# Linear attention: the projections are copied out of PSUM by ScalarE, in a new order of TensorE, with the first batch begun one stage earlier

## The chip, the cores and the metric

The kernel runs on one core of a Trainium2 chip. The metric is the device time of one execution in microseconds (us), the median of several runs. Before the change three runs took 798.65, 802.92 and 803.46 us, median 802.92. The profiled execution is a further one: it took 798.25 us, of which its instructions span 796.3 us. All times on the time axis below count from the start of that span.

## The reference

Four blocks follow one another on x (8 batches, 256 tokens, 256 features), each as a gated residual: masked cross attention of 8 heads on the context (stage A), attention with 4 of 16 heads chosen by a router per batch (stage B), linear attention on the context (stage C), and a mixture of 8 experts whose tokens are chosen by a Sinkhorn iteration (stage E). The change concerns stage C and its seam to stage B. Stage C is, for each batch, with h the layer norm of x and ctx the context:

```python
qh = split_heads(layernorm(h @ wq, gamma, beta))      # 16 heads of depth 16
kh = split_heads(layernorm(ctx @ wk, gamma, beta))
vh = split_heads(layernorm(ctx @ wv, gamma, beta)) * em
q_prime = relu(qh) + 1e-6
k_prime = (relu(kh) + 1e-6) * em
kv  = einsum('bhnd,bhne->bhde', k_prime, vh)
z   = 1 / (einsum('bhnd,bhd->bhn', q_prime, k_prime.sum(-2)) + 1e-6)
att = einsum('bhnd,bhde,bhn->bhne', q_prime, kv, z)
x   = x + tanh(g) * layernorm(att @ dense_w + dense_b, gamma, beta)
```

All is computed in float32.

## The kernel before

The five engines have a program each, written out by hand, and meet by semaphores. Everything stays on the chip from the first loads to the output. The tokens of a batch are two tiles of 128 rows. There is no planner: the order of the calls on an engine is the order of its queue, and `need(engine, semaphore, value)` is a wait in that queue.

Stage B runs over 16 pairs of heads (two per batch). Stage C runs in turns. Turn i of each engine works on three batches: i + 2 (context transposes, query and key/value projection), i + 1 (query transposes, keys, values, keys by values) and i (numerators, division, output projection), and VectorE also closes batch i - 1 (output norm, and the statistics and norm of the tokens for stage E).

The key/value projection of a batch (`project_kv`, L1081 to L1089) is eight matmuls into PSUM banks 2 and 3. ScalarE squares them for the norm (`squares_kv`, L854), GpSimd forms the reciprocal deviation (`rstd`, L390 to L405), ScalarE scales the values from PSUM (`masked_values`, L838) and VectorE forms the keys from PSUM (`keys`, L575 to L588). The next projection may overwrite the banks only when both have read them: it waits for `c_kp` and `c_vm`. The query projection goes into bank 1 and is normed from there by ScalarE (`norm_q`, L823). Query transposes and output projection share bank 4, context and attention transposes bank 0, and the transposes of h use bank 6 together with the numerators.

TensorE's order in a turn (L1163 to L1186) is: numerators(i), context transposes(i + 2), query projection(i + 2), query transposes(i + 1), attention transposes(i), key/value projection(i + 2), gate logits in the last two turns, keys by values(i + 1), output projection(i), transposes of h(i - 1). VectorE's (L656 to L672): division(i), output norm(i - 1), keys(i + 1), token statistics(i - 1), the add of 1e-6 to the queries(i + 1) (`queries`, L590), own sums(i + 1), token norm(i - 1), output statistics(i). The first context transposes of the stage come behind stage B's last transposes of h (L1058, L1188). ScalarE begins the stage only when the last output of stage B's attention is there (L901). GpSimd forms some constant rows of stage C (L369 to L388) after its last scaling of stage B.

The stage's tiles lie in an arena that starts again at offset 0 (L213), so they overlap those of stage B.

Of the kernel before, what the change touches and what calls it, by code (L numbers as in the profile page):

```python
# [10 lines left out]
ALU = mybir.AluOpType  # L11
# [57 lines left out]
def build(nc, io):  # L69
# [5 lines left out]
    with ExitStack() as ctx:  # L75
# [137 lines left out]
        taken[0] = 0  # L213
        ctxT = carve([P, ND, S])
        unused_sq = carve([P, 6, D])
        ss_c = sb("ss_c", [P, 6])
        var_c = sb("var_c", [P, 6])
        rstd_c = sb("rstd_c", [P, 6])
        v_scale = sb("v_scale", [P, NT])
# [77 lines left out]
        c_cT_ps = sem("c_cT_ps"); c_cT = sem("c_cT"); c_q_ps = sem("c_q_ps"); c_kv_ps = sem("c_kv_ps")  # L297
        c_qss = sem("c_qss"); c_kvss = sem("c_kvss"); c_rq = sem("c_rq"); c_rkv = sem("c_rkv")
# [12 lines left out]
        def pool_late(pool, ch, token_rstd, out_rstd_a):  # L311
# [40 lines left out]

            def run():
# [12 lines left out]
                token_rstd(2 * B - 2)  # L366


                pool.wait_ge(c_w_in, 16 * C_LOADS)  # L369
                for r in range(2):  # L370
                    ch.step(pool_.tensor_scalar(gated_rows[:, r, :], norm_rows[:, r, :], gates[:, 1:2], 1.0, ALU.mult,
                                                ALU.mult))
                ch.step(pool_.tensor_tensor(em_pair[:, :, 0], em[:, :], em[:, :], ALU.mult))
                ch.step(pool_.tensor_copy(em_pair[:, :, 1], em[:, :]))
                ch.wait()
                pool.wait_ge(b_oT, PAIR_N)

                for r in range(2):
                    ch.step(pool_.tensor_tensor(block_rows[:, r, :, :],
                                                norm_rows[:, r, :].rearrange("p (k n) -> p k n", n=P),  # L380
                                                head_block[:, :].unsqueeze(1).broadcast_to([P, ND, P]), ALU.mult))
                ch.step(pool_.tensor_tensor(half_mask[:, :], head_cols[:, 0:HP_C // 2], head_cols[:, HP_C // 2:], ALU.add))
                ch.wait()

                for r in range(2):
                    last = pool_.tensor_tensor(half_rows[:, r, :, :], block_rows[:, r, :, 0:DH], block_rows[:, r, :, DH:],
                                               ALU.add)
                last.then_inc(c_const, 1)  # L388

                def rstd(done, ready, b, cut):  # L390
                    need(pool, done, b + 1)
                    if b:
                        need(pool, c_qn, b)
                        need(pool, c_vm, b)
                        need(pool, c_kp, b)
                    ch.step(pool_.tensor_scalar(var_c[:, cut], ss_c[:, cut], 1.0 / D, 1e-6, ALU.mult, ALU.add))
                    ch.wait()
                    n = cut.stop - cut.start
                    ins = pool_.tensor_tensor(rstd_c[:, cut], var_c[:, cut], half[:, 0:n], ALU.pow)
                    if cut.stop == 6:  # L400
                        ch.step(ins)
                        ch.wait()
                        ins = pool_.tensor_tensor(v_scale[:, :], rstd_c[:, 4:6], em_pair[:, NT * b:NT * b + NT, 0],
                                                  ALU.mult)
                    ins.then_inc(ready, 1)  # L405
# [17 lines left out]
                def turn(i, first=True, second=True, third=True, past=True):  # L423
                    if second:
                        mask_columns(i + 1)
                    if third:
                        add_beta(i)
                    if first:
                        rstd(c_qss, c_rq, i + 2, slice(0, 2))
                    if past:  # L430
                        token_rstd(2 * B + i - 1)
                    if first:
                        rstd(c_kvss, c_rkv, i + 2, slice(2, 6))
                    if third:
                        out_rstd(i)

                turn(-2, second=False, third=False, past=False)
                token_rstd(2 * B - 1)
                turn(-1, third=False, past=False)
                turn(0, past=False)  # L440
                for i in range(1, B - 2):
                    turn(i)
                turn(B - 2, first=False)
                turn(B - 1, first=False, second=False)
# [5 lines left out]
        def dve_late(dve, ch, token_stats, token_norm, out_stats_a, out_norm_a):  # L450
# [77 lines left out]
            def run():  # L528
# [60 lines left out]

                def queries(b):  # L590

                    need(dve, c_relu, b + 1)
                    dve_.tensor_scalar(qpT_c[:, :, :], qpT_c[:, :, :], 1e-6, None, ALU.add).then_inc(c_qp, 1)
# [62 lines left out]
                def turn(i, first=True, second=True, third=True, past=True):  # L656
                    if third:
                        divide(i)
                    if past:
                        out_norm(i - 1)  # L660
                    if second:
                        keys(i + 1)
                    if past:
                        ch.wait()
                        token_stats(i - 1)
                    if second:
                        queries(i + 1)
                        own_sums(i + 1)
                    if past:
                        token_norm(i - 1, 2 * B + i - 1, h_all[:, NT * (i - 1):NT * i, :])  # L670
                    if third:
                        out_stats(i)  # L672

                token_norm(B - 1, 2 * B - 1)
                turn(-1, third=False, past=False)
                turn(0, past=False)
                for i in range(1, B - 2):
                    turn(i)
                turn(B - 2, first=False)
                turn(B - 1, first=False, second=False)  # L680


# [93 lines left out]
        def act_late(act, copy_hT):  # L776
# [29 lines left out]

            def run():
                for n in range(PAIR_N):
# [9 lines left out]
                    elif b >= 2:  # L818
                        copy_hT(b - 2, B + b - 2, 1)
                    copy_pT(n)  # L820
                copy_hT(B - 2, 2 * B - 2, 4)

                def norm_q(b):  # L823

                    need(act, c_rq, b + 1)
                    need(act, c_qT_ps, b)
                    for t in range(NT):
                        last = act_.activation(qn_c[:, t, :], banks[1][:, D * t:D * t + D], ACT.Copy,
                                               scale=rstd_c[:, t:t + 1])
                    last.then_inc(c_qn, 1)  # L830

# [1170 lines left out]
```

## Time and profile before

| | |
|---|---|
| runs | 798.65, 802.92, 803.46 us; median 802.92 |
| profiled execution | 798.25 us, span 796.3 us, granted clock 0.938 of full speed on the mean |
| TensorE | 690.1 us busy (87%) |
| VectorE | 481.5 us busy (60%) |
| ScalarE | 354.7 us busy (45%) |
| GpSimd | 341.5 us busy (43%) |
| chain that ended last | TensorE 79%, VectorE 10%, issue 4%, ScalarE 2%, GpSimd 2%, DMA 1% |
| DMA | 16.79 MB, mostly in the first three of 40 slices |

PE is TensorE's matmul, PEld its weight load, DVE is VectorE, ACT ScalarE, POOL GpSimd, SP the engine that issues most DMAs. Busy shares are means over stages with different limits. L1087 is line 1087 of the kernel. The name arena stands for many tiles cut from one buffer, bank for all PSUM banks. A float32 matmul of the program is two instructions in the trace, so the eight rows of a query projection are four matmuls of the program.

### The profile page before, as it was taken

The numbers are of one execution on the slowest core, as the hardware profiler recorded it, in microseconds if no ns is written. First come the engines' busy times: TensorE is split into PE (matmuls) and PEld (weight loads), VectorE is DVE, ScalarE is ACT, GpSimd is POOL, SyncE is SP. The second block draws the span as 40 slices with busy tenths as digits, with TensorE's granted clock in tenths as the row PEclk, the third lists the DMA queues.
The fourth block names the chain that finished last, engine by engine and source line by source line (L and its number), as shares of the span: only waits on it lengthen the run. The fifth ranks groups of instructions, "written<-read, shape, count | busy, mean of one in ns | idle before, by whom it ended". The sixth has DMA issues, their size and how long they took to land.

```text
span 796.3 us, 11372 instructions
## 1 busy us (share of the span) xinstructions
PE 690.1 (87%) x3536; PEld 435.6 (55%) x3536; DVE 481.5 (60%) x1330; ACT 354.7 (45%) x934; POOL 341.5 (43%) x600
## 2 busy tenths in 40 slices
PE   1989999999999999999988999986877678732798
PEld 1445555555555555555556777764544446631577
DVE  2456576675756757657586566662466656546933
ACT  1366555566555664656454455543534332000122
POOL 4646465474655746537355465634233232100000
PEclk9999999999999999999999999998999987555799
DMA  8810000000000000000000000030000000000003
GB/s 275 280 44 1 1 0 1 1 1 2 1 1 0 1 2 1 1 2 0 1 1 1 2 1 2 1 106 1 1 1 0 1 1 0 1 0 0 0 1 106
DMA packets 17802, 16.79 MB, mean 21 GB/s; under 512 B 4049, under 2 KB 16849, under 8 KB 17745
## 3 DMA queue, kind: packets, MB, share of 16 engines
q1 hardware_dynamic: 16736, 15.55, 6.1%
q8 instruction: 29, 0.48, 0.2%
q10 hardware_dynamic: 1008, 0.53, 0.2%
q14 instruction: 29, 0.23, 0.1%
HBM read 13.99 MB, written 2.10 MB: 20 GB/s over the span
## 4 chain that ended last, share of the span: by engine, by line
PE 79%; DVE 10%; issue 4%; ACT 2%; POOL 2%; DMA 1%; POOLq 0%; SPq 0%; DVEq 0%; ACTq 0%
PE bank L1795 17%; PE bank L1856 8%; PE bank L1882 7%; PE bank L1864 7%; PE bank L1087 5%; PE bank L1891 4%; PE bank L961 3%; PE bank L1843 3%; PE bank L1150 2%; PE bank L987 2%; PE bank L1237 2%; PE bank L1012 2%; PE bank L1272 2%; PE bank L1246 2%; PE bank L972 2%
## 5 line engine op out<-in xcount | busy, mean ns | idle before, releaser
L1795 PE MATMUL bank<-arena 128*128 128x512 f32 x256 | 124.6, 611 | 3.8 <-ACT arena L1649 2.6
L1379 POOL TENSOR_TENSOR rnorm<-sumsq,half 128x8 f32<-128x8 f32 x48 | 80.0, 1668 | 4.0
L1795 PEld LDWEIGHTS bank<-arena 128*128 128x128 f32 x256 | 44.4, 192 | 54.7 <-issue 48.2
L1384 POOL TENSOR_SCALAR probs<-probs,recip_a 128x512 f32<-128x512 f32 x64 | 44.7, 706 | 68.3 <-DVE recip_a L1522 66.9
L1856 PE MATMUL bank<-arena 64*128 64x512 f32 x256 | 72.3, 641 | 1.9 <-ACT arena L1665 1.0
L1384 POOL TENSOR_SCALAR scores<-scores,recip_a 128x512 f32<-128x512 f32 x64 | 43.9, 693 | 62.8 <-DVE recip_a L1522 60.7
L1683 ACT ACTIVATE scores<-scores,negmax 128x512 f32<-128x512 f32 x64 | 45.7, 714 | 55.4 <-DVE negmax L1515 55.4
L1683 ACT ACTIVATE probs<-probs,negmax 128x512 f32<-128x512 f32 x64 | 45.8, 721 | 54.4 <-DVE negmax L1515 54.4
L1882 PE MATMUL bank<-probsT,arena 128*64 128x256 f32 x512 | 62.3, 385 | 1.8 <-ACT hT_all L1673 1.1
L1515 DVE CUSTOM_DVE_ANT_0 scores<-bank,mask_row 128x512 f32<-128x512 f32 x64 | 41.5, 685 | 31.3 <-PE bank L1856 18.9
L1504 DVE TENSOR_TENSOR arena<-bank,rnorm 128x512 f32<-128x512 f32 x48 | 33.1, 690 | 38.1 <-POOL rnorm L1379 36.3
L1527 DVE COPY probsT<-bank 128x512 f32<-128x512 f32 x64 | 43.9, 685 | 18.8 <-PE bank L1864 17.7
L349 POOL TENSOR_SCALAR probs<-probs,recip_b 128x256 f32<-128x256 f32 x64 | 33.0, 527 | 46.3 <-DVE recip_b L512 46.3
L1515 DVE CUSTOM_DVE_ANT_0 probs<-bank,mask_row 128x512 f32<-128x512 f32 x64 | 41.4, 685 | 18.6 <-PE bank L1856 18.5
L1689 ACT ACTIVATE probsT<-bank 128x512 f32<-128x512 f32 x64 | 37.9, 592 | 32.5 <-PE bank L1864 32.5
L1087 PE MATMUL bank<-w_c,arena 128*128 128x512 f32 x64 | 37.7, 742 | 16.7 <-issue 16.7
L1882 PEld LDWEIGHTS bank<-probsT,arena 128*64 128x64 f32 x512 | 34.3, 136 | 31.1 <-DVE probsT L1527 9.4
L1673 ACT ACTIVATE hT_all<-bank 128x256 f32<-128x256 f32 x48 | 16.5, 380 | 56.3 <-PE bank L1789 56.3
L1499 DVE TENSOR_REDUCE sumsq<-arena 128x8 f32<-128x512 f32 x48 | 32.6, 680 | 12.8 <-ACT arena L1655 12.8
L790 ACT ACTIVATE probs<-bank,negmax_b 128x256 f32<-128x256 f32 x64 | 29.4, 472 | 23.5 <-DVE negmax_b L507 23.5
L1655 ACT ACTIVATE arena<-bank 128x512 f32<-128x512 f32 x48 | 28.2, 588 | 21.2 <-PE bank L1795 20.6
L1864 PEld LDWEIGHTS bank<-ident,probs 128*128 128x128 f32 x256 | 28.8, 141 | 14.2 <-issue 9.0
(215 smaller groups left out, 1464.2 us busy)
## 6 DMA issues: line engine op xcount, KB each, us to landing
head_tab<-in_head_weights SPq DMA_DIRECT2D x1, 3072.0 KB
c_all<-in_ctx SPq DMA_DIRECT2D x4, 512.0 KB, 10.4
x_all<-in_x SPq DMA_DIRECT2D x4, 512.0 KB, 10.9
head_tab<-in_L_ffn_experts SPq DMA_DIRECT2D x1, 2048.0 KB, 8.4
out<-x_all SPq DMA_DIRECT2D x8, 256.0 KB, 2.1
arena<-in_L_xattn_Wkv SPq DMA_DIRECT2D x2, 512.0 KB, 10.1
h_all<-in_L_xattn_Wq SPq DMA_DIRECT2D x1, 512.0 KB, 11.0
h_all<-in_L_xattn_Wo SPq DMA_DIRECT2D x1, 512.0 KB, 14.4
```

The source lines that it names most:

```text
L1087: last = pe_.matmul(banks[2 + t][:, :], ctxT[:, k, P * t:P * t + P], w_c[:, 1:3, k, :], start=k == 0, stop=k == ND - 1)
L1379: pool_.tensor_tensor(rnorm[:, i, :], sumsq[:, i, :], half[:, 0:HA], ALU.pow).then_inc(a_rn, 1)
L1384: pool_.tensor_scalar(tile, tile, recip_a[:, at:at + 1], 1.0, ALU.mult, ALU.mult).then_inc(a_sc, 1)
L1504: dve_.tensor_tensor(heads(normed[:, i % 2, :]), heads(banks[kq_bank(b, i)][:, :]), across(rnorm[:, i, :], DH), ALU.mult).then_inc(a_kn, 1)
L1515: dve_.tensor_tensor_reduce(out=prob_ring[g % 2][:, jj, :], in0=banks[2 + jj][:, :], in1=mask_row[:, :], scale=-8.0, scalar=3e38, op0=ALU. ...
L1527: dve_.tensor_copy(queries_of(probsT[:, 0, :], g % NT), banks[4][:, :].rearrange("p (k n) -> p k n", n=P)) .then_inc(a_pT[0], 1)
L1683: act_.activation(tile, tile, ACT.Exp, bias=negmax[:, at:at + 1], scale=-1.0, accum_out=rowsum[:, at:at + 1]).then_inc(a_ex, 1)
L1689: act_.activation(queries_of(probsT[:, 1, :], g % NT), banks[5][:, :].rearrange("p (k n) -> p k n", n=P), ACT.Copy).then_inc(a_pT[1], 1)
L1795: last = pe_.matmul(banks[bank][:, :], xT_a[:, k, P * t:P * t + P], w[:, k, :], start=k == 0, stop=k == ND - 1)
L1856: last = pe_.matmul(banks[2 + jj][:, :], qT_a[rows, b % 2, p, P * qt:P * qt + P], kT_a[rows, b % 2, p, :], start=True, stop=True)
L1864: last = pe_.transpose(banks[4 + jj][:, P * kt:P * kt + P], prob_ring[g % 2][:, jj, P * kt:P * kt + P], ident[:, :])
L1882: last = pe_.matmul(banks[6][DH * jj:DH * jj + DH, 0:S], v_a[:, b % 2, kt, at:at + DH], probsT[:, jj, S * kt:S * kt + S], start=kt == 0, s ...
```

## The change

- **Copies out of PSUM.** `project_kv(b, t)` is now called for each half (one bank). ScalarE's `take_kv(b, t)` squares a half and copies it into a new SBUF tile `kv_c`, two deep. `keys` and `masked_values` read `kv_c`. A projection half waits for `c_kv`, the copy of the batch before. The statistics `ss_c`, `rstd_c`, `v_scale` and the context transposes `ctxT` are two deep too.
- **The add of 1e-6 to the queries** goes from VectorE to GpSimd.
- **New orders.** TensorE's turn is changed as shown; the transposes of h move to bank 0, one turn later; the context transposes run three batches ahead. The copies of ScalarE and the small work of GpSimd follow the new order; ScalarE's norm of the queries moves one batch ahead.
- **Begin in stage B.** In the last pair of stage B TensorE does context transposes and query projection of batch 0 ahead of the probability transposes, and the two halves of the projection around the last values; the context transposes of batch 1 follow the last output projection. The tiles no longer overlap those of stage B. GpSimd's constant rows are formed in pairs 5, 7 and 9 of stage B.

```diff
-        taken[0] = 0
-        ctxT = carve([P, ND, S])
+        ctxT = carve([P, 2, ND, S])
+        kv_c = carve([P, 2, NT, 2 * D])
...
# GpSimd, stage B's loop and the turn
-                token_rstd(2 * B - 2)
-                pool.wait_ge(c_w_in, 16 * C_LOADS)
...
+                    if n == 5:
+                        gate_rows()
+                    if n == 7:
+                        cut_rows()
+                    if n == 9:
+                        fold_rows()
...
+                def queries(b):
+                    need(pool, c_relu, b + 1)
+                    pool_.tensor_scalar(qpT_c[:, :, :], qpT_c[:, :, :], 1e-6, 1.0, ALU.add, ALU.mult).then_inc(c_qp, 1)
...
+                def turn(i):
+                    if i >= 1:
+                        out_rstd(i - 1)
+                    if i + 1 < B:
+                        rstd_kv(i + 1)
+                        mask_columns(i + 1)
+                        if i == -1:
+                            token_rstd(2 * B - 1)
+                        queries(i + 1)
+                    if i >= 0:
+                        add_beta(i)
+                    if i + 2 < B:
+                        rstd_q(i + 2)
+                    if i >= 1:
                         token_rstd(2 * B + i - 1)
...
# VectorE, keys
-                    need(dve, c_kvss, b + 1)
-                    need(dve, c_vm, b + 1)
+                    need(dve, c_kv, NT * b + NT)
                     need(dve, c_sum_ps, b)
                     for t in range(NT):
-                        ch.step(dve_.scalar_tensor_tensor(kp_c[:, t, :], banks[2 + t][:, 0:D], rstd_c[:, 2 + t:3 + t],
-                                                          norm_rows[:, 0, :], ALU.mult, ALU.mult))
+                        ch.step(dve_.scalar_tensor_tensor(kp_c[:, t, :], kv_c[:, b % 2, t, 0:D],
+                                                          rstd_c[:, b % 2, 2 + t:3 + t], norm_rows[:, 0, :], ALU.mult,
+                                                          ALU.mult))
...
# ScalarE
+            def take_kv(b, t):
+
+                need(act, c_kv_ps, NT * b + t + 1)
+                need(act, c_rkv, b - 1)
+                need(act, c_kp, b - 1)
+                need(act, c_vm, b - 1)
+                for w in range(2):
+                    at = 2 + NT * w + t
+                    last = act_.activation(unused_sq[:, at, :], banks[2 + t][:, D * w:D * w + D], ACT.Square,
+                                           accum_out=ss_c[:, b % 2, at:at + 1])
+                if t == NT - 1:
+                    last.then_inc(c_kvss, 1)
+                act_.activation(kv_c[:, b % 2, t, :], banks[2 + t][:, :], ACT.Copy).then_inc(c_kv, 1)
...
+            def turn(i):
+                if i == 0:
+                    copy_hT(B - 1, 2 * B - 1, 0)
+                if i >= 2:
+                    copy_hT(i - 2, 2 * B + i - 2, 0)
+                if i + 1 < B:
+                    relu(i + 1)
+                    masked_values(i + 1)
+                if i + 2 < B:
+                    squares_q(i + 2)
+                if i >= 0:
+                    copy_attT(i)
+                if i + 2 < B:
+                    take_kv(i + 2, 0)
+                    norm_q(i + 2)
+                if i + 3 < B:
+                    copy_ctxT(i + 3)
+                if i + 2 < B:
+                    take_kv(i + 2, 1)
...
# TensorE
+            def project_kv(b, t):
+                need(pe, c_cT, b + 1)
+                if b:
+                    need(pe, c_kv, NT * (b - 1) + t + 1)
+                else:
+                    need(pe, b_ex, 2 * PAIR_N)
...
+            def turn(i, logits=()):
+                if i >= 0:
+                    numerators(i)
+                if i == 0:
+                    need(pe, c_cT, 3)
+                    transposes_h(2 * B - 1, 0)
+                if i >= 2:
+                    need(pe, c_cT, min(i + 3, B))
+                    need(pe, c_aT, i)
+                    transposes_h(2 * B + i - 2, 0, h_all[:, NT * (i - 2):NT * (i - 1), :])
+                if i + 1 < B:
+                    transposes_q(i + 1)
+                if i + 2 < B:
+                    project_q(i + 2)
+                if i >= 0:
+                    transposes_att(i)
+                if i + 2 < B:
+                    project_kv(i + 2, 0)
+                if i >= 0:
+                    out_project(i)
+                if i + 3 < B:
+                    transposes_c(i + 3)
+                if logits:
+                    need(pe, c_qn, B)
+                    pe.wait_ge(n_hT, 2 * B + logits[-1] + 1)
+                for b in logits:
+                    gate_logits(b)
+                if i + 1 < B:
+                    keys_by_values(i + 1)
+                if i + 2 < B:
+                    project_kv(i + 2, 1)
...
+                    if n == PAIR_N - 1:
+                        pe.wait_ge(c_w_in, 16 * C_LOADS)
+                        pe.wait_ge(c_w, 1)
+                        transposes_c(0)
+                        project_q(0)
                     if n:
                         transposes_p(n, 0)
                         transposes_p(n, 1)
+                project_kv(0, 0)
                 values(PAIR_N - 1)
+                project_kv(0, 1)
                 project_out(B - 1)
+                transposes_c(1)
                 transposes_h(2 * B - 2, 4)
```

## Rows read from the trace of the kernel before

**Rows 1.** Stretches: length, then busy us (instructions) of PE, PEld, DVE, ACT, POOL; granted clock; DMA.
```profile
541.00:564.30 23.30, 16.35 (x70) 10.38 (x70) 4.87 (x15) 10.03 (x38) 6.73 (x16) 0.85 0.00 1
...
564.30:576.50 12.20, 10.72 (x62) 6.94 (x62) 5.90 (x14) 6.62 (x22) 4.26 (x9) 1.00 0.00 0
...
612.10:629.20 17.10, 13.03 (x66) 7.98 (x66) 10.85 (x30) 6.80 (x23) 5.64 (x11) 0.90 0.00 1
```

**Rows 2.** One turn in time: start, length, engine, line, operation, [idle before].
```profile
612.08 1.14 PE L1132 MATMUL bank<-arena 64*128 64x256 f32 x8 [0.84 <-ACT hT_all L1673]
...
613.25 1.31 DVE L621 STREAM_TRANSPOSE arena<-bank 128x512 f32<-128x512 f32 x2 [0.77 <-PE bank L1132]
...
616.12 0.66 PE L1142 MATMUL bank<-ident,arena 128*128 128x128 f32 x4 [0.15 <-DVE arena L630]
...
619.32 0.43 DVE L588 TENSOR_SCALAR arena<-arena 128x512 f32<-128x512 f32 x1
...
619.85 5.37 PE L1087 MATMUL bank<-w_c,arena 128*128 128x512 f32 x8 [3.07 <-issue]
...
625.15 0.69 PE L1115 MATMUL bank<-v_ones,arena 128*64 128x66 f32 x16
...
625.76 1.99 PE L1150 MATMUL bank<-dense_c,arena 128*128 128x256 f32 x8
...
626.82 0.73 DVE L1475 TENSOR_SCALAR h_all<-x_all,mv_n,rstd_n 128x256 f32<-128x256 f32 x2
...
627.80 0.69 DVE L635 TENSOR_TENSOR arena<-bank,norm_rows 128x512 f32<-128x512 f32 x1 [0.25 <-PE bank L1150]
...
629.16 1.13 PE L1132 MATMUL bank<-arena 64*128 64x256 f32 x8 [0.84 <-ACT hT_all L1673]
```

**Rows 3.** TensorE in order of time, seam of the stages and first turns.
```profile
533.87 1.04 PE L998 MATMUL bank<-ident,probs 128*128 128x128 f32 x8
...
540.88 0.66 PE L1789 MATMUL bank<-ident,h_cur 128*128 128x128 f32 x4 [1.49 <-DVE h_cur L1475]
...
543.54 3.60 PE L1087 MATMUL bank<-w_c,arena 128*128 128x512 f32 x8
...
564.29 1.13 PE L1132 MATMUL bank<-arena 64*128 64x256 f32 x8 [1.21 <-DVE arena L613]
...
573.92 0.69 PE L1115 MATMUL bank<-v_ones,arena 128*64 128x66 f32 x16
```

**Rows 4.** Groups by line and shape: busy us, mean ns, idle before.
```profile
L843 ACT ACTIVATE v_ones<-bank,v_scale 128x256 f32<-128x256 f32 x10 | 4.2, 478 | 0.0
...
L835 ACT ACTIVATE arena<-bank 128x512 f32<-128x512 f32 x4 | 2.4, 597 | 4.7 <-PE bank L1067 4.7
...
L415 POOL TENSOR_TENSOR x_all<-x_all,gated_rows 128x512 f32<-128x512 f32 x5 | 6.3, 1267 | 0.0
...
L399 POOL TENSOR_TENSOR rstd_c<-var_c,half 128x4 f32<-128x4 f32 x4 | 4.2, 1056 | 0.3
...
L1384 POOL TENSOR_SCALAR scores<-scores,recip_a 128x512 f32<-128x512 f32 x64 | 43.9, 693 | 62.8 <-DVE recip_a L1522 60.7
```

**Rows 5.** GpSimd and VectorE in order of time, in stage B.
```profile
469.96 0.93 POOL L349 TENSOR_SCALAR probs<-probs,recip_b 128x256 f32<-128x256 f32 x2 [3.15 <-DVE recip_b L512]
...
526.28 0.67 DVE L547 TENSOR_TENSOR x_all<-x_all,bo_b 128x512 f32<-128x512 f32 x1
...
526.46 1.30 POOL L349 TENSOR_SCALAR probs<-probs,recip_b 128x256 f32<-128x256 f32 x2 [0.61 <-DVE recip_b L512]
```

**Rows 6.** TensorE and VectorE in order of time, end of stage C.
```profile
667.99 5.12 PE L1159 MATMUL bank<-w_gate,hT_all 128*128 128x8 f32 x24
...
673.04 1.15 PE L1115 MATMUL bank<-v_ones,arena 128*64 128x66 f32 x16
...
689.08 3.76 PE L1150 MATMUL bank<-dense_c,arena 128*128 128x256 f32 x8
...
704.31 0.29 DVE L690 TENSOR_SCALAR gate_e<-bank 128x128 f32<-128x128 f32 x1 [3.88 <-PE bank L1159]
```

More of the change, by code:

```diff
@@ L375, in run @@
[L375 to L382, printed above, removed]
@@ L819, in run @@
                         copy_hT(b - 2, B + b - 2, 1)
+                    if n == PAIR_N - 1:
+                        act.wait_ge(c_w_in, 16 * C_LOADS)
+                        copy_ctxT(0)
                     copy_pT(n)
-                copy_hT(B - 2, 2 * B - 2, 4)
[L823 to L830, printed above, removed]
@@ L907, in run @@
+                for i in range(-1, B):
                     turn(i)
-                turn(B - 2, first=False)
-                turn(B - 1, first=False, second=False)
+                copy_hT(B - 2, 3 * B - 2, 0)
                 copy_hT(B - 1, 3 * B - 1, 4)
@@ L1023, in project_out, with transposes_c @@
                 last.then_inc(b_wo_ps, 1)
+            def transposes_c(b):
+                if b == 0:
+                    need(pe, b_q, PAIR_N)
+                need(pe, c_cT, min(b, 2))
+                need(pe, c_aT, b - 2)
+                for k in range(ND):
+                    for t in range(NT):
+                        last = pe_.transpose(banks[0][:, S * k + P * t:S * k + P * t + P],
+                                             c_all[:, NT * b + t, P * k:P * k + P], ident[:, :])
+                last.then_inc(c_cT_ps, 1)
@@ new lines, in project_q @@
+            def project_q(b):
+                if b == 0:
+                    need(pe, b_k, PAIR_N)
+                    need(pe, n_hT, 2 * B - 2)
+                else:
+                    need(pe, n_hT, B + b + 1)
+                need(pe, c_qn, b)
+                need(pe, c_qss, b)
+                for t in range(NT):
+                    for k in range(ND):
+                        last = pe_.matmul(banks[1][:, D * t:D * t + D], hT_all[:, b, k, P * t:P * t + P],
+                                          w_c[:, 0, k, :], start=k == 0, stop=k == ND - 1)
+                last.then_inc(c_q_ps, 1)
@@ new lines, in numerators @@
+            def numerators(b):
+                need(pe, c_qp, b + 1)
+                need(pe, c_kvm, b + 1)
+                need(pe, c_att, b)
+                if b == 0:
+                    need(pe, b_x, B)
+                    need(pe, b_oT, PAIR_N)
+                for dt in range(ND):
+                    for g in range(2):
+                        rows = slice(DH * g, DH * g + DH)
+                        own = kv_own[rows, dt, :, :, :].rearrange("p h w e -> p (h w e)")
+                        last = pe_.matmul(banks[6 + g][:, S * dt:S * dt + S], own, qpT_c[rows, dt, :], start=True,
+                                          stop=True)
+                last.then_inc(c_num_ps, 1)
@@ new lines, in transposes_att @@
+            def transposes_att(b):
+                need(pe, c_att, b + 1)
+                need(pe, c_cT, min(b + 3, B))
+                if b == 0:
+                    need(pe, n_hT, 2 * B)
+                if b >= 2:
+                    need(pe, n_hT, 2 * B + b - 1)
+                for k in range(ND):
+                    for g in range(2):
+                        at = S * k + P * g
+                        last = pe_.transpose(banks[0][:, at:at + P], att_c[:, g, k, :], ident[:, :])
+                last.then_inc(c_aT_ps, 1)
```

406 lines of the change are left out of this document (157 added, 249 removed).

## The prediction, before the result was known

> **What bounds the kernel now.** I read the busy times by stretch first. Stage C, the linear attention, runs from 541 to 704 us. One inner turn of it takes 17.1 us, in which TensorE counts 13.0 us busy, VectorE 10.9, ScalarE 6.8 and GpSimd 5.6 [rows 1]: no engine is full, so a circle of waits sets the turn. Then the order of time in one turn. The numerators of batches 3 and 4 start at 612.08 and 629.16, 17.08 us apart [rows 2]. TensorE finishes the attention transposes at 616.78 (616.12 + 0.66) and next has the key/value projection, which starts at 619.85 after 3.07 us idle; it starts 0.1 us behind the end of VectorE's last keys instruction (619.32 + 0.43) [rows 2]. The keys are read straight from PSUM banks 2 and 3, so the next projection can't overwrite them earlier. Once started, it takes 5.37 us, against 3.60 for the same eight matmuls at 543.54 [rows 2, 3]: the granted clock of the turn is 0.90, part of it at the lower level. Everything later in the turn (keys by values 625.15, out projection 625.76, statistics) hangs on it; a further 0.84 us goes to the ScalarE copy of h ahead of the numerators [rows 2].
>
> A full-clock turn of TensorE without these waits is 17.08 - 3.07 - (5.37 - 3.60) - 0.84 - 0.2 of small gaps = **11.2 us**. That is the floor.
>
> **The change, part by part: the inner turn.** The projection now leaves PSUM by ScalarE into a two-deep buffer, so a projection half waits only for the copy of the batch before. Is the circle gone, or is there another? I walk the new orders with K = 0 at the start of keys by values of batch i.
> - TensorE: second projection half from 0.6 to 2.4 (half of 3.60 is 1.8), then numerators(i) at 2.4. One input is VectorE's own sums; the work behind them on VectorE starts at 626.82, 1.67 after 625.15 [rows 2], so they are ready at 1.8: in time.
> - VectorE goes on with the token norm and the output statistics. Now it is free at 613.25 - 0.77 = 612.48, 4.4 after its K (625.15 - 17.08 = 608.07), of which 0.25 was a wait for the out projection [rows 2], gone in the new order: free at 4.1. Numerators end at 3.5, so the division starts at 4.1, not at once. From its start to the attention transposes is 616.12 - 613.25 = 2.87 [rows 2]: 7.0.
> - TensorE meanwhile: h transposes 0.5, query transposes (these wait for the statistics, 4.2), query projection 1.7, idle about 0.4, attention transposes at 7.0, first half to 9.4.
> - ScalarE ahead of the copy of the attention: GpSimd's reciprocal deviations of keys and values now stand behind its output deviation, which needs the statistics of 4.1; two powers of at most 1.06 [rows 4] and five short instructions, 2.8 in all, end near 7.0. Then masked values, 2 x 0.48, two squares of about that length, and the copy, 0.60 [rows 4]: done at 9.4. Out projection at 9.5 to 11.5, context transposes 0.5: next K at **12.0**.
> - Keys on VectorE: division, out norm and keys take 619.75 - 613.25 = 6.5 us [rows 2], to 10.6: before 12.0, so off the path with some 1.3 us to spare.
>
> The ScalarE load becomes 6.8 + 2 x 0.60 = 8.0 us [rows 1, 4]: hidden by the 12 us turn; without that cover 1.2 us. The 1e-6 add on queries goes from VectorE to GpSimd; the same form of GpSimd is 0.69 [rows 4]. It is done before the next numerators need it, about 5 us later.
>
> Here a collision is unpriced: GpSimd's query add (0.69) and beta add (1.27 [rows 4]) now fall on VectorE's out norm and keys. In the stage before, two scalings of GpSimd take 0.93 alone (469.96) and 1.30 when VectorE adds two SBUF tensors at 526.28 [rows 5]: 0.4 lost. In the turn of before, the beta add lies beside the stream transposes instead. Lower bound 0. Upper bound: both block VectorE in full, 1.96 us, of which 1.3 is slack: 0.7 on the turn. I take 0.4, nearer the row at 526. The change also gives keys a second SBUF operand. By the Trainium skill (SBUF — State Buffer, "Who interferes with whom", and the section on the two sides) VectorE instructions with two SBUF inputs and GpSimd instructions lock each other out for a whole instruction. The row at 526 agrees; by that rule in full, keys would end at 12.6 and the turn would be 12.7.
>
> Turn: 12.0 + 0.4 = **12.4 us**, bounds 11.2 (floor) and 13.5 (12.7 plus 0.8 of handovers I may have missed, the size of the one at 629.16). Five such turns lie between keys by values of batch 1 (573.92 [rows 3]) and of batch 6, 5 x 17.08 = 85.4 us now. The first lacks an out norm (-0.7), the last context transposes (-0.5): 62 - 1 = 61. Gain 24.4, bounds 30 and 19.
>
> **The start.** Context transposes, query and key/value projection of batch 0 and the context transposes of batch 1 move into the last pair of stage B. The query projection must wait for a ScalarE copy (bank 1), so the last probability transposes, at 533.87 now [rows 3], go to about 536.6. Adding the projection halves, values come at 539.4, out projection at 542.2 and the transposes of h (540.88 now [rows 3]) at 545.8: 4.9 us later, with some 6 us of TensorE work done. From there: copy of h 547.1, query transposes 547.2, query projection and first half of batch 1 to 551.3, keys by values(0) at 551.8 (keys need 546.6 + 2.1 = 548.7), second half, numerators(0) at **554.2** against 564.29 [rows 3]. With numerators 1.1, h, query transposes and query projection the division (ready 558.2) comes last again; keys by values(1) at 563.0 against 573.92: gain **10.9**. Bounds: 8 (h transposes 3 us later, if half the moved work shows) and 13.
>
> GpSimd's constant rows move into pairs 5, 7 and 9 of stage B. An odd pair leaves GpSimd 3.15 us idle [rows 5]. All three sets lie now in the stretch at 541, where GpSimd is busy 6.73 us with them and others [rows 1]: at most 2.2 each on average. Cost 0; without the cover at most 6.7 in all. SP's queue is unchanged: the expert load waits for the last selection, issued ahead of nothing that moved. The extra semaphore waits are on things already done.
>
> **The end.** Turn 6 has no projection to shorten. Keys by values(7) now stand behind out projection and three batches of gate logits; 673.04 is 13.7 after batch 6 (573.92 + 85.4 = 659.3) now [rows 3, 6]. The logits take 5.1 us and afterwards the clock is at the lower level: the out projection of eight matmuls takes 3.76, against 1.99 at full clock [rows 2, 6]. In the new order, attention transposes 7.0, copy 8.5, out projection to 10.5 or 12.4, logits to 15.7 or 17.6: I take 16.5, so 2.8 lost (bounds 2 and 4). In turn 7 the out projection comes ahead of the logits, not behind: it starts at 9.0 after K and ends at 12.7 at the lower clock; statistics, deviations, norms, last transposes and logits then need 11.5 us as now (692.84 to 704.31 [rows 6]), plus 1.3 because logits of batches 3 to 6 now crowd into that gap: 25.5 in place of 704.31 - 673.04 = 31.3. Gain 5.8, bounds 8 and 3.
>
> **Sum.** 10.9 + 24.4 - 2.8 + 5.8 = **38.3 us**. Against the profiled execution's own 798.25 us (span 796.3 and 1.95 around it): 760.0. The median of the runs, 802.92, stands 4.7 above that execution, one run of three at 798.65 and two near 803. Which of the two levels the next runs take I can't tell; the same gain in proportion on the median gives 764.3. I take the middle, **762**.
>
> **Rivals.**
> (a) TensorE becomes the bound: the division and copy waits vanish, 11.2 a turn, 5 x 1.2 = 6 us more, and the end keeps its clock for some 4 more: 752. For it: 13.0 busy shrinks to 11.2 as soon as the clock stays up. Against: VectorE is free only at 4.1. Chance 0.12.
> (b) A new wait: ScalarE's queue. Masked values wait for GpSimd, which waits for VectorE's output statistics; the attention copy and with it the out projection are queued behind. If the collisions above also hit that GpSimd chain, a turn is 14: 5 x 1.6 = 8 more: 770. For it: the price of 1.30 for 0.93. Chance 0.12.
> (c) The change doesn't do what it says: keys by values still wait for keys, and keys for the division, so a turn stays at 17. Only start and end count: 10.9 + 5.8 - 2.8 = 13.9, so 784 (786 in the middle of the levels). Against: that circle is 1.2 from numerators to division, 6.5 to the last of keys and 1.7 to the sums [rows 2], under 10 us. Chance 0.06.
> (d) Slower: the clock. After idle stretches TensorE runs at the lower of its levels: the new turn has waits of 0.3 to 0.5 at three places instead of one long one. If all of TensorE's 11.2 ran at the rate of 3.76 for 1.99 [rows 2, 6], a turn would be 21.3 + 0.9 = 22; 5 x 5.1 more than now, less about 8 of the edges: 816. It decides once more than about 70% of a turn is at the lower clock: 17.08 plus 13.9/5 is 19.9. Against: the one turn of now without the wait of 3 us, at 564 to 576, has a granted clock of 1.00 [rows 1]. Chance 0.03.
>
> **Numbers.** My forecast has 0.67. Its own bounds: turns -6 and +5.5, start and end together -4 and +5, levels -2 and +2; I let these and (a) and (b) reach from **747 to 778**, leaving out (c) and (d) and a tenth of the rest. A difference under 1% (8 us) can't be told from none here, as the runs of one kernel differ by 0.6%. Faster by more than 1%: 0.93; within 1%: 0.04 (the low tail of (c) and (b)); slower: 0.03, case (d).
>
> **What would show it.** In the profile after: numerators 12.4 us apart with no idle stretch over 0.6 ahead of a projection half, each half 1.8 us; granted clock near 1.00 from 565 to 625; numerators(0) near 554; out projection of turn 7 ahead of the logits; last GpSimd-to-VectorE handover unchanged. Wrong if numerators are still over 15 us apart, if the wait ahead of keys by values names keys, or if the first transposes of stage C push stage B's end by more than 7 us.

## The result and the profile after

The changed kernel takes 761.41 us (median of 4 runs, 756.9 to 763.06) against 801.01 us for the kernel before, run beside it: a ratio of **0.950, 95% interval 0.947 to 0.953**. The forecast was 762, the range 747 to 778. The profiled execution after took 761.24 us (span 759.5).

First the busy times by stretch of the kernel after, the answer to [rows 1]; the columns are the same.

```profile
602.50:614.50 12.00, 11.39 (x66) 7.15 (x66) 11.46 (x29) 8.00 (x25) 7.12 (x12) 1.00 0.00 0
...
626.50:641.50 15.00, 11.69 (x72) 8.68 (x72) 12.35 (x32) 4.93 (x13) 6.94 (x12) 0.89 0.01 2
641.50:666.70 25.20, 19.27 (x89) 15.99 (x88) 15.17 (x42) 2.57 (x7) 4.82 (x9) 0.52 0.00 0
```

An inner turn is now 12.0 us at a granted clock of 1.00. TensorE (11.39) and VectorE (11.46) are both nearly full; ScalarE has the forecast 8.0. The last two stretches, turn 6 and the end, run at 0.89 and 0.52. VectorE has 0.6 us more work per turn than before although its 1e-6 add is gone: its instructions have become longer.

One turn in time says which. Kernel after, VectorE, GpSimd and TensorE mixed; start, length, engine, line, operation, [idle before and what ended it]:

```profile
614.49 0.69 PE L1095 MATMUL bank<-v_ones,arena 128*64 128x66 f32 x16
615.11 1.98 PE L1068 MATMUL bank<-w_c,arena 128*128 128x512 f32 x4
617.02 1.14 PE L1112 MATMUL bank<-arena 64*128 64x256 f32 x8
...
621.46 0.66 PE L1126 MATMUL bank<-ident,arena 128*128 128x128 f32 x4
621.96 1.88 PE L1068 MATMUL bank<-w_c,arena 128*128 128x512 f32 x4
622.23 1.23 DVE L663 SCALAR_TENSOR_TENSOR x_all<-arena,rstd_y,x_all 128x256 f32<-128x256 f32 x2
622.34 0.85 POOL L426 TENSOR_SCALAR arena<-arena 128x512 f32<-128x512 f32 x1
623.27 1.32 POOL L431 TENSOR_TENSOR x_all<-x_all,gated_rows 128x512 f32<-128x512 f32 x1
623.39 1.88 DVE L595 SCALAR_TENSOR_TENSOR arena<-arena,rstd_c,norm_rows 128x256 f32<-128x256 f32 x2
624.06 1.99 PE L1135 MATMUL bank<-dense_c,arena 128*128 128x256 f32 x8 [0.22 <-ACT arena L870]
626.03 0.43 DVE L602 TENSOR_SCALAR arena<-arena 128x512 f32<-128x512 f32 x1
626.51 0.69 PE L1095 MATMUL bank<-v_ones,arena 128*64 128x66 f32 x16 [0.46 <-DVE arena L602]
```

The idle 3.07 us ahead of the projection [rows 2] is gone, each half takes 1.9 us, and TensorE's largest waits are 0.2 to 0.5. The two GpSimd adds (L426, L431) lie beside VectorE's output norm (L663) and keys products (L595), which take 1.23 and 1.88 us there.

The marks by which the whole is added up are the same rows in every kernel: number 13 of the h transposes of stage B, counted from 0 (th13), the eight keys by values (K0 to K7), and the first gate result. In the kernel before, th13 is the first row below; then come those of the kernel after: th13, K0, numerators(0), K1, K7 and the gate. K6 is the row at 626.51 above.

```profile
533.40 0.63 PE L1789 MATMUL bank<-ident,h_cur 128*128 128x128 f32 x4 [0.93 <-DVE h_cur L1475]
```

```profile
536.40 0.63 PE L1819 MATMUL bank<-ident,h_cur 128*128 128x128 f32 x4 [0.93 <-DVE h_cur L1505]
...
556.19 0.69 PE L1095 MATMUL bank<-v_ones,arena 128*64 128x66 f32 x16
...
558.72 1.13 PE L1112 MATMUL bank<-arena 64*128 64x256 f32 x8
...
567.07 0.69 PE L1095 MATMUL bank<-v_ones,arena 128*64 128x66 f32 x16
...
641.52 0.69 PE L1095 MATMUL bank<-v_ones,arena 128*64 128x66 f32 x16
...
666.75 0.29 DVE L693 TENSOR_SCALAR gate_e<-bank 128x128 f32<-128x128 f32 x1 [4.50 <-PE bank L1143]
```

This execution came to th13 3.0 us later, with a granted clock of 0.98 in the first 100 us against 1.00 in the execution before, and of the eight executions below with the same code ahead of th13, this one included, four come to it at 533.2 to 533.8 and four at 535.9 to 537.1; what decides between the two is open. So the stretches are counted from th13. In us, from the profiled execution of each kernel:

| kernel | th13 to K1 | K1 to K6, five turns | K6 to K7 | K7 to first gate | sum |
|---|---|---|---|---|---|
| before | 40.52 | 85.38 | 13.74 | 31.27 | 170.91 |
| after | 30.67 | 59.44 | 15.01 | 25.23 | 130.35 |
| after, again (control) | 30.67 | 59.42 | 16.83 | 24.92 | 131.84 |
| copy alone, old order | 38.79 | 60.38 | 11.73 | 31.43 | 142.33 |
| new order, no copy | 37.64 | 81.54 | 14.65 | 25.24 | 159.07 |
| start not moved | 29.90 | 59.43 | 17.46 | 25.06 | 131.85 |
| add on VectorE | 29.73 | 58.14 | 15.08 | 25.25 | 128.20 |
| beta add earlier | 29.00 | 56.98 | 17.15 | 24.82 | 127.95 |
| idle products at the end | 30.67 | 59.41 | 13.78 | 24.01 | 127.87 |
| three of these together | 29.89 | 56.99 | 13.79 | 22.53 | 123.20 |

The last row joins "start not moved", "beta add earlier" and "idle products at the end". Before to after, 40.6 us are gained: 9.85 at the start, 25.9 in five turns, 6.0 at the end, and 1.3 lost in turn 6. Less the 3.0 of th13 and 0.6 behind the first gate, that is the 37.0 between 798.25 and 761.24.

### The profile page after: what moved, and what is told of

Same layout as the page of the kernel before. It is cut to its first block, busy times and chain, and to the rows that moved or that the text cites. A ratio compares the mean times of both kernels' runs of the same rounds, so it can differ in the third digit from the quotient of the medians.

```text
span 759.5 us, 11406 instructions
## 1 busy us (share of the span) xinstructions
PE 682.8 (90%) x3536; PEld 430.4 (57%) x3536; DVE 485.6 (64%) x1322; ACT 364.7 (48%) x950; POOL 353.0 (46%) x608
## 4 chain that ended last, share of the span: by engine, by line
PE 77%; DVE 14%; POOL 3%; issue 3%; ACT 2%; DMA 1%; SPq 0%; POOLq 0%; DVEq 0%; ACTq 0%
PE bank L1825 18%; PE bank L1886 8%; PE bank L1912 8%; PE bank L1894 7%; PE bank L1921 4%; PE bank L971 4%; PE bank L1873 3%; PE bank L997 2%; PE bank L1267 2%; PE bank L1022 2%; PE bank L1302 2%; PE bank L1276 2%; PE bank L982 2%; PE bank L1008 2%; PE bank L1031 2%
## 5 line engine op out<-in xcount | busy, mean ns | idle before, releaser
L1873 PEld LDWEIGHTS bank<-ident,arena 128*128 128x128 f32 x192 | 23.0, 141 | 24.8 <-issue 14.6
L1894 PE MATMUL bank<-ident,probs 128*128 128x128 f32 x256 | 34.0, 275 | 1.6 <-DVE probsT L1557 1.4
## 6 DMA issues: line engine op xcount, KB each, us to landing
x_all<-in_x SPq DMA_DIRECT2D x4, 512.0 KB, 10.5
h_all<-in_L_xattn_Wo SPq DMA_DIRECT2D x1, 512.0 KB, 13.8
```

Source lines behind the costliest of these rows:

```text
L1873: last = pe_.transpose(banks[kqT_bank(b, i)][:, P * p:P * p + P], normed[:, i % 2, P * p:P * p + P], ident[:, :])
L1894: last = pe_.transpose(banks[4 + jj][:, P * kt:P * kt + P], prob_ring[g % 2][:, jj, P * kt:P * kt + P], ident[:, :])
```

## The experiments

Theory at the outset: the release of the PSUM banks gives the inner turns, the begin in stage B gives the start, and GpSimd's adds cost VectorE up to 0.4 a turn. Rivals: the new order alone gives the turns; the start comes from something else; the collision costs nothing, or the whole 1.36 us by which output norm and keys products are longer in the turn above (1.23 for 0.88 and 1.88 for 0.87).

### New order without the copy

```diff
-                act_.activation(kv_c[:, b % 2, t, :], banks[2 + t][:, :], ACT.Copy).then_inc(c_kv, 1)
...
                 if b:
-                    need(pe, c_kv, NT * (b - 1) + t + 1)
+                    need(pe, c_kp, b)
+                    need(pe, c_vm, b)
```

Keys and values are read from the banks again; the halves, the order and the start stay.

> New orders and early begin are kept, but keys and values are read from PSUM again and a projection half waits for both readers of the batch before. Theory (the release of the banks is what shortens the turn): the first projection half now starts behind the last keys instruction, some 3.5 us later than in the changed kernel, and everything to keys by values follows: a turn of about 15 us in place of 12.0, five turns and a part of a sixth, 15 to 18 us more: 776 to 780 us. Rival (the new order alone does it, the wait was hidden anyway): the turn stays within 0.5 us of 12.0 and the time at 759 to 765 us.

Measured: 788.69 us, ratio 0.987 (0.983 to 0.990). Busy times of this kernel by stretch, two of its turns, and then its GpSimd, VectorE and TensorE in time:

```profile
605.20:621.80 16.60, 12.93 (x65) 8.15 (x64) 10.66 (x28) 7.00 (x22) 7.44 (x12) 0.90 0.01 1
621.80:636.80 15.00, 11.33 (x67) 7.32 (x66) 10.65 (x28) 7.00 (x22) 7.44 (x12) 1.00 0.00 0
```

```profile
613.65 1.31 POOL L431 TENSOR_TENSOR x_all<-x_all,gated_rows 128x512 f32<-128x512 f32 x1
613.77 0.86 DVE L596 SCALAR_TENSOR_TENSOR arena<-bank,rstd_c,norm_rows 128x256 f32<-128x256 f32 x2
...
615.55 0.43 DVE L603 TENSOR_SCALAR arena<-arena 128x512 f32<-128x512 f32 x1
616.08 2.77 PE L1068 MATMUL bank<-w_c,arena 128*128 128x512 f32 x4 [3.58 <-DVE arena L603]
618.64 2.81 PE L1135 MATMUL bank<-dense_c,arena 128*128 128x256 f32 x8
```

The projection half waits 3.58 us for the last keys, as the whole projection did before [rows 2]. Behind that wait the half takes 2.77 instead of 1.88, the out projection 2.81 instead of 1.99: the clock of the turn is 0.90. The one turn at 1.00 takes 15.0, which is what I had expected of all five; that the clock falls in four of them I had not. The new order alone shortens five turns by 3.8 us of 25.9.

### The copy alone, in the old order

```diff
+                    for t in range(NT):
+                        last = act_.activation(kv_c[:, b % 2, t, :], banks[2 + t][:, :], ACT.Copy)
+                    last.then_inc(c_kv, 1)
...
                     need(pe, c_cT, b + 1)
-                    need(pe, c_kp, b)
-                    need(pe, c_vm, b)
+                    need(pe, c_kv, b)
```

This is the kernel before with the copy, keys and values read from it, and the whole projection waiting for the copy.

> The kernel before, its orders and its start of stage C, with one part of the change alone: ScalarE copies both projection banks to a two-deep SBUF tile, keys and values read that, and the next projection waits for the copy. Theory (the release of the banks carries the gain of the inner turns, in either order): TensorE no longer waits 3.07 us and keeps its clock, a turn falls from 17.1 to 12.2 to 12.8 us, five turns: 22 to 25 us less than before, 774 to 778 us; start and end as before. Rival (only the new order makes the release worth anything, since copy and squares come late in ScalarE's old queue): a turn of 15 us or more and 788 us or more.

Measured: 771.74 us, ratio 0.965 (0.962 to 0.968). One of its turns by busy times, and in time:

```profile
596.00:608.10 12.10, 11.18 (x67) 7.34 (x66) 10.73 (x30) 7.84 (x24) 5.43 (x11) 1.00 0.01 2
```

```profile
596.01 0.69 PE L1122 MATMUL bank<-v_ones,arena 128*64 128x66 f32 x16
...
600.12 1.13 PE L1139 MATMUL bank<-arena 64*128 64x256 f32 x8 [0.84 <-ACT hT_all L1680]
...
601.58 1.27 POOL L417 TENSOR_TENSOR x_all<-x_all,gated_rows 128x512 f32<-128x512 f32 x1
...
604.55 3.60 PE L1094 MATMUL bank<-w_c,arena 128*128 128x512 f32 x8
605.63 0.88 DVE L583 SCALAR_TENSOR_TENSOR arena<-arena,rstd_c,norm_rows 128x256 f32<-128x256 f32 x2
...
608.08 0.69 PE L1122 MATMUL bank<-v_ones,arena 128*64 128x66 f32 x16
```

The copy alone takes the turn from 17.08 to 12.08. The wait of 3.07 is gone, and with it the lower clock (projection 3.60, granted clock 1.00). The 0.84 ahead of the numerators [rows 2] stays in this order, and yet the turn is only 0.06 longer than the 12.02 of the new one. In the ledger the copy alone has nearly all of the five turns (25.0 of 25.9), nothing of the end, and 1.7 of the start. Of the start's 9.85, the new order alone has 2.9; the other 5.2 need both, since with the order alone the first two projection halves wait for the keys (2.57 and 2.28 us, by that kernel's trace).

### Start not moved

```diff
-                    if n == PAIR_N - 1:
-                        ...
-                        transposes_c(0)
-                        project_q(0)
...
                 transposes_h(2 * B - 2, 4)
+                transposes_c(0)
+                project_q(0)
+                project_kv(0, 0)
+                project_kv(0, 1)
+                transposes_c(1)
```

Batch 0 begins behind the last h transposes, on ScalarE and GpSimd too; all else is as after.

> Stage C begins only behind stage B's last transposes of h, with context transposes, query projection and both halves of batch 0; all else as in the changed kernel. Theory of the prediction (the 10 us at the start come from beginning in stage B): numerators of batch 0 move back by most of 10 us, 768 to 772 us. Rival (they come from the new order behind it: norm of the queries a batch ahead, no idle stretch of 5 us for TensorE; the 6 us of moved work were then done in gaps that now lie elsewhere): keys by values of batch 0 come 0 to 2 us later only, 761 to 764 us.

Measured: 759.73 us, ratio 0.950 (0.947 to 0.952), against 0.950 of the kernel after: no difference. Stretches of 24 us at the seam, this kernel and then after, with the query projection of batch 1 in each:

```profile
535.00:559.00 24.00, 20.80 (x111) 13.62 (x109) 10.69 (x28) 14.78 (x48) 7.74 (x17) 1.00 0.00 1
...
548.45 1.89 PE L1056 MATMUL bank<-w_c,hT_all 128*128 128x256 f32 x8
```

```profile
536.00:560.00 24.00, 21.30 (x106) 13.92 (x107) 8.89 (x26) 13.70 (x44) 6.80 (x16) 0.93 0.00 1
...
550.57 3.54 PE L1057 MATMUL bank<-w_c,hT_all 128*128 128x256 f32 x8
```

From th13 to K1 it is 29.90 against 30.67. The query projection at the lower clock (3.54 against 1.89) makes that difference: in the kernels "add on VectorE" and "beta add earlier", which begin in stage B too, it took 1.89, and the second of them has 29.00. So the begin in stage B is worth between -0.8 and +0.9 us. Moved ahead, that work holds back the last h transposes, from 7.5 us behind th13 here (541.27) to 12.2 after (548.57), and TensorE is busy without a wait from there in either kernel for most of the way. Nearly all of the start's gain is the order of the first turns and the copy.

What the order takes away shows in the kernel before. GpSimd has the deviation of stage B's last tokens in its queue behind the key/value statistics of batch 0; VectorE stands 9.65 us until it has it, and TensorE 5.07 us until the last h transposes:

```profile
552.20 1.11 PE L1789 MATMUL bank<-ident,h_cur 128*128 128x128 f32 x4 [5.07 <-DVE h_cur L1475]
```

The query projection behind that wait takes 3.75 us, at the lower clock, against 1.89. The copy alone keeps the wait (5.07 at 551.87). In the new order these transposes come behind numerators(0), without a wait: at 556.39 in the kernel "start not moved", at 559.91 in "new order, no copy".

### The add back on VectorE, the beta add earlier

```diff
# add on VectorE
+                def queries(b):
+                    need(dve, c_relu, b + 1)
+                    dve_.tensor_scalar(qpT_c[:, :, :], qpT_c[:, :, :], 1e-6, None, ALU.add).then_inc(c_qp, 1)
# beta add earlier (GpSimd's turn)
-                    if i >= 0:
-                        add_beta(i)
...
                         token_rstd(2 * B + i - 1)
+                    if i + 1 < B:
+                        if i >= 1:
+                            need(pool, n_h, 2 * B + i)
+                        add_beta(i + 1)
```

> The add of 1e-6 to the queries is back on VectorE, between token statistics and own sums, all else as in the changed kernel. If VectorE's own round sets the turn of 12.02 (its busy time is 11.5): 0.4 us more a turn, six turns, 2 to 3 us more. If TensorE's path sets it and VectorE only just fits: also up to 0.4 a turn, as there is no slack left; but if GpSimd's share of the blocking falls by its 0.85 us, the two cancel: 0 to 1 us. Faster than the changed kernel by 1 us or more would say that the collision with GpSimd costs more than the add itself.

> GpSimd's beta add (1.3 us) goes out of the stretch in which VectorE reads two SBUF tensors (output norm and keys) to the stretch behind the token norm, in which VectorE reads PSUM. All else as in the changed kernel. If the two block each other and VectorE's round is the bound: the two keys products fall from 1.88 to about 0.9 us and the second output norm pair from 1.23 to 0.9, and a turn shrinks from 12.0 by up to 1.2 us to TensorE's 11.2 to 11.5: 3 to 5 us less, 756 to 758 us. If TensorE's path (query transposes behind the statistics, copy of the attention) is at 12.0 by itself: the products shrink but the time stays within 1 us. If there is no blocking: neither moves.

Measured: 757.41 us, 0.948 (0.945 to 0.951), and 756.23 us, 0.945 (0.943 to 0.948); both intervals meet that of the kernel after, so the difference is read from the traces, one execution of each. First the kernel with the add on VectorE, then the one with the beta add earlier; GpSimd, VectorE and TensorE in time:

```profile
605.70 1.27 POOL L431 TENSOR_TENSOR x_all<-x_all,gated_rows 128x512 f32<-128x512 f32 x1
605.71 1.93 DVE L667 SCALAR_TENSOR_TENSOR x_all<-arena,rstd_y,x_all 128x256 f32<-128x256 f32 x2
...
607.56 0.87 DVE L594 SCALAR_TENSOR_TENSOR arena<-arena,rstd_c,norm_rows 128x256 f32<-128x256 f32 x2
```

```profile
598.69 0.68 DVE L646 TENSOR_TENSOR arena<-bank,norm_rows 128x512 f32<-128x512 f32 x1
598.86 1.27 POOL L431 TENSOR_TENSOR x_all<-x_all,gated_rows 128x512 f32<-128x512 f32 x1 [1.46 <-DVE h_all L1507]
599.41 0.75 DVE L650 BATCH_NORM_STATS2 stat_y<-arena 128x6 f32<-128x256 f32 x2
...
604.96 0.87 DVE L597 SCALAR_TENSOR_TENSOR arena<-arena,rstd_c,norm_rows 128x256 f32<-128x256 f32 x2
...
606.59 0.43 DVE L604 TENSOR_SCALAR arena<-arena 128x512 f32<-128x512 f32 x1
607.99 0.69 PE L1097 MATMUL bank<-v_ones,arena 128*64 128x66 f32 x16
```

The beta add now lies beside the output statistics, an instruction that reads PSUM (L646) and two with one input (L650), which take 0.68 and 0.75 as in the kernel after. The keys products take 0.87 again, VectorE ends its keys 0.97 us ahead of keys by values, and the turn is 11.61. Keys by values then start without a wait behind the context transposes: the path by the division and the copy of the attention sets the turn. With the add on VectorE (0.39), only the beta add is left to collide, now with the output norm (1.93); the turn is 11.8, and five take 58.1 against 59.4. By these traces, moving the add to GpSimd brought nothing: 0.39 taken off VectorE, 0.35 given back on the output norm, and the beta add pushed onto the keys.

### The end's clock, the control, and all together

The kernel after again:

> The changed kernel, unaltered, beside the three others of this set, so that differences under 1% can be read: 757 to 763 us, ratio to the kernel before 0.947 to 0.953, a turn of 12.0 us.

Measured: 760.55 us, 0.949 (0.946 to 0.952), as the first time.

Seven 128x512 products that nobody reads, spread over the last two turns, in TensorE's waits:

```diff
+            def busy(times):
+                for _ in range(times):
+                    pe_.matmul(banks[3][:, :], c_all[:, 0, 0:P], w_c[:, 1:3, 0, :], start=True, stop=True)
```

> In the last two turns of stage C TensorE does seven idle products of 128x512 (0.86 us each) into bank 3, which nobody reads any more, in the stretches in which it waits for the division and for the copy of the attention; the result is unchanged. If the end is paid in clock (out projection 3.36 and 3.78 in place of 1.99, numerators 2.08 in place of 1.13, logits 5.13 in place of 3.09): the granted clock of 626 to 667 rises from 0.66 to over 0.9 and the time falls by 4 to 6 us. Rival (the end is VectorE's chain of statistics and norms, and TensorE's slow matmuls lie beside it): the matmuls get shorter and the time falls by less than 1.5 us.

Measured: 758.25 us, 0.947 (0.945 to 0.949): 2.3 us below the control, between the two expectations, and with intervals that meet. The granted clock of 626 to 667 rose from 0.67 in the control to 0.82, not to over 0.9. The gate logits of turn 6 and the keys by values behind them, in the control, and then the idle products' kernel with its last two stretches:

```profile
638.93 5.12 PE L1143 MATMUL bank<-w_gate,hT_all 128*128 128x8 f32 x24
643.99 1.15 PE L1095 MATMUL bank<-v_ones,arena 128*64 128x66 f32 x16
```

```profile
626.00:639.80 13.80, 12.33 (x80) 8.47 (x80) 12.37 (x31) 4.71 (x13) 5.28 (x10) 1.00 0.01 2
639.80:663.80 24.00, 18.05 (x97) 13.42 (x96) 15.34 (x45) 2.57 (x7) 5.73 (x11) 0.76 0.00 0
...
637.12 2.74 PE L1143 MATMUL bank<-w_gate,hT_all 128*128 128x8 f32 x24
...
648.74 3.58 PE L1135 MATMUL bank<-dense_c,arena 128*128 128x256 f32 x8
```

Turn 6 runs at 1.00 and takes 13.8 us (16.8 in the control, 15.0 in the first execution after), the logits 2.74; but the out projection of turn 7 still takes 3.58, and the end gains 0.9 only.

Last, the beta add earlier, the start not moved and the idle products in one kernel:

> The changed kernel with three things together: GpSimd's beta add behind the token norm (turn 11.6), stage C begun behind stage B's last transposes of h, and the idle products at the end. If the three add up: 3 us from the turns, 1 us or none from the start, 1 to 5 us from the end: 750 to 755 us, under every kernel so far. If the late start only looked free because of where the clock fell at the end: 755 to 758 us.

Measured: **752.23 us, ratio 0.939 (0.937 to 0.941)**, against 0.946 to 0.952 of the control: better than both kernels. Against the control the ledger has 2.4 in the turns, 3.0 in turn 6, 2.4 at the end, 0.8 at the start.

## Why the prediction was right, and where its steps missed

- **The inner turn**, 12.4 forecast, 12.02 measured; five turns 59.4 for 61. The circle named (keys read from PSUM hold the next projection) is the one: the copy alone ends it. The walk's stations came true: numerators at 2.5 after K (2.4), attention transposes at 7.0 (7.0), out projection at 9.6 (9.5). But its two terms were sized wrongly against each other. The path walked to 12.0 is 11.6 without the beta add (beta add earlier: attention transposes at 6.65). And keys were not "off the path with some 1.3 us to spare": the collision took 0.35 + 1.01 = 1.36 us and used that up, so VectorE's own round closes at 12.0 (10.6 forecast for keys, plus 1.36), 0.4 above that path. One of the signs set for being wrong came with it: the wait ahead of keys by values names keys (0.46 at 626.51). So that the turn came within 0.4 is partly luck, a path taken 0.4 too long against a collision taken too small. The collision's size was taken near the row at 526 [rows 5]. That row shows what GpSimd lost: VectorE's add took 0.67 there, as in all its eight executions, and lost nothing that shows. Here VectorE lost 1.36, nearer the upper bound of 1.96.
- **The start**, 10.9 forecast, 9.85 measured. The last probability transposes (539.67) and the h transposes (548.57) come, less the 3.0, at 536.7 and 545.6, as forecast (536.6, 545.8). Numerators(0) come at 555.7, not 554.2: the query projection took 3.54 at the lower clock, 1.65 more. The step that failed is the cause: I gave the gain to the begin in stage B, and without it nothing is lost. The new order took away the 5.07 us wait for the last h transposes and the copy the waits for keys; the forecast has no term for the new order without the moved start. GpSimd's constant rows in pairs 5, 7 and 9 cost nothing, as forecast: the kernel with the beta add earlier has them there too and comes to th13 at 533.18.
- **Turn 6**, 16.5 forecast, 15.0 and 16.8 in two executions. The out projection ends 12.2 and 12.0 us behind K6 in them, near the second of my two cases (10.5 or 12.4). What differs is the logits, which I had at 5.1 in either case: 3.09 in the one and 5.12 in the other. The loss was taken at 2.8 and measured at 1.3 and 3.1.
- **The end**, 25.5 forecast, 25.2 and 24.9 measured. This is the new order's: 25.2 without the copy, 31.4 with the copy alone. Which of its moves does it was not tried apart.
- **The sum**, 38.3 forecast, 40.6 from th13 to the first gate: 1.1 less at the start, 1.5 more in the turns, 1.5 more in turn 6, 0.2 more at the end. The 3.0 us lost ahead of th13 hid this in the profiled execution's time. So a time 0.6 us from the forecast is luck in part. Two sums of the prediction are a little off without weight for it: its terms for the copy of the attention add up to 9.5, not 9.4, and the share of the lower clock in rival (d) to nearly 80%, not 70%.
- **The rivals.** (a) TensorE as the bound at 11.2 a turn did not come, but the kernel with the beta add earlier goes to 11.6. (b) ScalarE's queue: the GpSimd chain ahead of it was struck too (the scale of the values, L416, takes 0.48, against 0.19 before), but the out projection waits 0.22 for ScalarE, no more; the collision that counts struck VectorE. (c) is excluded by 12.02. (d) did not come in the turns (clock 1.00), but its mechanism is real: four of five turns without the copy ran at 0.90 behind a wait of 3.58, with 16.2 to 17.1 us instead of 15.0.

## What to carry to other kernels

Where the next matmul waits for a slow reader of a PSUM bank, copy the bank out on an engine with time to spare: two copies of 0.6 us a turn on ScalarE bought 5.0, part of it as clock. Before the order of a stage is blamed or praised, time it without the other parts of the change: here the copy alone had 29 of the 40 us, and the moved start none. When work goes to GpSimd, look at what VectorE does in the same microsecond; here an add cost nothing beside instructions with an operand in PSUM.

## What the runs showed of the hardware

- The keys products took 0.88 with both large operands in SBUF and no GpSimd beside them (copy alone), 0.86 with one operand in PSUM beside a 1.31 us GpSimd add (no copy), and 1.88 with both in SBUF beside that add (after). Either one alone costs nothing; the two together cost 1.0 us. The Trainium skill (SBUF — State Buffer, "Who interferes with whom") says that a VectorE instruction with two SBUF inputs contends with a GpSimd instruction that reads SBUF, and one with at most one SBUF input, outside the two-port modes (in which it uses both of its SBUF ports), does not. The three traces agree with both halves of it. The 12.7 us that the prediction worked out by that rule in full did not come: keys end 12.0 behind K, not 12.6, as the two adds took 0.35 and 1.01 from VectorE and not their whole lengths. The loss shows in the rows as a longer VectorE instruction, not as a wait, and lies in one instruction each time: of the two keys products the first took 1.49 for 0.48 and ended 0.29 behind the end of the beta add; of the two output norms the second took 0.83 for 0.48 and ended 0.27 behind the end of the query add.
- An instruction with a single input in SBUF can wait as well. In the division, the 128x32 TENSOR_SCALAR of the kernel after (L634) takes 0.19 in seven turns. In turn 7 the beta add lies beside it, from 646.60 to 647.87, and it takes 1.07, to 647.91. In the turn of before it ends 0.04 behind the end of that add too (614.95) and takes 0.35.
- Both sides pay. The output norm took 1.23 for 0.88, and GpSimd's query add, 0.62 where VectorE's output norm is not beside it, took 0.85. Kernel after, GpSimd in time, the add of the first batch, to be read against the row at 622.34 above:

```profile
552.25 0.62 POOL L426 TENSOR_SCALAR arena<-arena 128x512 f32<-128x512 f32 x1 [1.47 <-ACT arena L862]
```

- The granted clock at the end differs between executions of one kernel: the same 24 logits products took 3.09 and 5.12 us. What decides it was not settled.
